# One table fewer by one-hot picks in the seventh block of a recommendation tower

## The chip, the core and the metric

The kernel runs on one core of a Trainium2 chip. The metric is the device time of one execution in microseconds. TensorE (PE) does matmuls and transposes, VectorE (DVE) and ScalarE (ACT) move and convert data, GpSimd (POOL) issues the gathers, SyncE (SP) issues the plain transfers. The five run side by side and meet at semaphores.

## The reference

For 2048 samples it looks up 26 embedding rows of 128 numbers, takes all pair products, and feeds a small network:

```python
e = jnp.stack([tbl_0[ids[:, 0]], ..., tbl_25[ids[:, 25]]], axis=1)     # 2048 x 26 x 128
sd = jnp.einsum('bfd,bd->bf', e, dense)
ss = jnp.einsum('bfd,bgd->bfg', e, e)
z = jnp.concatenate([dense, sd, ss[:, iu, ju]], axis=1)                # iu, ju: upper triangle
h = jnp.concatenate([z, dense], axis=1)
h = jnp.maximum(h @ W_top1 + b_top1, 0.0)
h = jnp.maximum(h @ W_top2 + b_top2, 0.0)
y = h @ W_top3
```

The tables have 1000, 1250, 12500 or 125000 rows. Everything is float32.

## The kernel before

The samples are cut into 16 tiles of 128, two tiles to a block, so there are eight blocks. A tile needs 27 vectors per sample (the dense one and 26 embeddings) with the feature dimension on the partitions. An embedding comes there in one of two ways.

**Gather and turn.** GpSimd issues one indirect DMA per tile and table (line 489), which brings 128 rows of 128 numbers into rows_in. The vectors of a tile stand in groups of four, the first of them the dense one, which SyncE loads; rows_in is a ring of eight groups. A group's number of gathers is so three in the first and four in the next three; the fifth holds what is left. TensorE transposes the group's members into turn_ps (turn(), line 511) once all its gathers have landed, and ACT copies them out into vecs (line 866). Below, (13, 3) is the turn of tile 13, group 3, counted from 0. GpSimd goes through tiles and groups in order and waits only for room in the ring.

**Pick.** Nine small tables (HOT, all of 1000 or 1250 rows) lie in SBUF as a high and a low half, in chunks of 125 rows: eight chunks for 1000 rows, ten for 1250. For a block of 256 samples DVE compares the ids with the row numbers (line 732) and makes a one-hot matrix for up to four chunks at once; TensorE multiplies each chunk's high half (line 528) and low half (line 530) with it. One such pair of matmuls is a step, or pick. Two tables are a unit, the ninth one by itself another; ACT copies a finished unit into picked (line 843) and from there into vecs for each tile (place_picked(), line 881). SyncE loads the ids of each unit, spread over all partitions (load_ids(), line 423). HOT_TABLES says how many of the nine are picked in each block; the others are gathered there.

**What sets the order.** The program writes the order of every engine out by hand. Each tile has four bursts of pair products (products(), line 547), and between(t, i) lists what follows burst i of tile t, here written (t, i) in brackets with the word burst: picks for the block ahead, turns of the next tile, and the layers of an earlier group. steps_after(t, i) is the number of picks done by then: a straight run through each block's steps, one block ahead of the tile. The order of the last tiles comes from ending(). ending() places the turns of tile 14 and 15 by itself; the turns of tile 13 stand in the bursts of tile 12, and so on back: TURN_AFTER = [0, 1, 1, 2, 3, 3] says after which burst.

The lines that the change touches through HOT_TABLES:

```python
units = [(n, range(i, min(i + 2, HOT_TABLES[n]))) for n in range(BLOCKS) for i in range(0, HOT_TABLES[n], 2)]
...
for t in range(TILES):
    arrive = [0] + [f + 1 for f in range(F) if f not in HOT[:HOT_TABLES[t // BLOCK]]]
    members.append([arrive[g:g + GATHER_GROUP] for g in range(0, len(arrive), GATHER_GROUP)])
```

and the gather's loop on GpSimd:

```python
for t in range(TILES):
    for g, group in enumerate(members[t]):
        k = group_at[t] + g
        if k >= E_RING:
            pool.wait_ge(turned, k - E_RING + 1)
        ...                            # one indirect DMA for each member but the dense one
```

Of the kernel before, what the change touches and what calls it, by code (L numbers as in the profile page):

```python
# [49 lines left out]
ACT_LOADS = [0, 2, 4]  # L50

HOT = [0, 7, 8, 10, 15, 22, 23, 24, 6]
HOT_TABLES = [8, 8, 9, 8, 9, 9, 9, 8]
GROUPS = [2, 2, 2, 2, 2, 2, 2, 1, 1]
KR, KR_A = 125, 112

# [12 lines left out]
def dlrm_kernel(nc, dense, ids, id_columns, tables, w1, b1, w2, b2, w3, out):  # L69
# [13 lines left out]
    BLOCKS = TILES // BLOCK  # L83
    assert len(HOT_TABLES) == BLOCKS and max(HOT_TABLES) == NH
    chunks = [tables[f].shape[0] // KR for f in HOT]
# [6 lines left out]

    units = [(n, range(i, min(i + 2, HOT_TABLES[n]))) for n in range(BLOCKS) for i in range(0, HOT_TABLES[n], 2)]
    UNITS = len(units)
# [19 lines left out]
# [3 lines that stand above are left out]
# [20 lines left out]
    def steps_after(t, i):  # L137

        b = t * BURSTS + i + 1
        if b <= RAMP:  # L140
            x = b * (PER_BLOCK + RAMP)
        else:
            x = RAMP * (RAMP + PER_BLOCK) + RAMP * (b - RAMP) * (FLAT - RAMP - PER_BLOCK) // (FLAT - RAMP)
        n, k = divmod(x + RAMP, RAMP * PER_BLOCK)
        here, then = steps_to[units_to[min(n + 1, BLOCKS)]], steps_to[units_to[min(n + 2, BLOCKS)]]
        return here + (then - here) * k // (RAMP * PER_BLOCK)
# [22 lines left out]
    late = {part: [] for part in ("layer1", "layer2", "layer3")}  # L169
    for i in range(HOT_TABLES[1], NH):  # L170
        after[0, 1 + 2 * (i - HOT_TABLES[1])] += [("table", i, 0)]
    after[2, 0] += [("w1_add", 0, 0)]
# [82 lines left out]
    def at_first():  # L255

        out = []
        n = steps_after(0, -1)
        table_after = {chunk_at[i] - 3 * HOT_WIDE: i for i in range(2, HOT_TABLES[1])}
        assert max(table_after) < n  # L260
# [728 lines left out]
```

How the kernel before makes its waits and increments, by code:

```python
        def wait_taken(eng, number):  # L366
            eng.wait_ge(bank_taken[number % 2], number // 2 + 1)
# [39 lines left out]
        @block.sync  # L408
# [3 lines left out]
            def load_dense(t):  # L412
                k = group_at[t]
                if k >= E_RING:
                    sp.wait_ge(turned, k - E_RING + 1)
                sp.dma_start(rows_in[:, k % E_RING, 0, :],
                             dense.rearrange("(p t) d -> t p d", t=TILES)[t]).then_inc(dense_landed[t % 2], 16)
# [1 line left out]
            def load_ids(u):  # L419
                if u >= ID_RING:
                    sp.wait_ge(hot_made, hots_to[u - ID_RING + 1])
                m = len(units[u][1])
                sp.dma_start(id_rows[:, u % ID_RING, 0:m * WIDE].rearrange("p (m n) -> p m n", m=m),
                             unit_ids(u).unsqueeze(0).to_broadcast([P, m, WIDE])
                             ).then_inc(id_rows_landed[u % ID_RING], 16)
# [4 lines left out]
            load_ids(1)  # L430
            load_table(sp, 3)
            load_ids(2)
            load_table(sp, 5)
            load_table(sp, 6)
            load_dense(1)
            load_table(sp, 7)
            load_ids(3)
            for i in range(HOT_TABLES[1], NH):
                if room_of[i] in room_of[:i]:
                    sp.wait_ge(table_lo, lows_to[1 + max(k for k in range(i) if room_of[k] == room_of[i])])
                load_table(sp, i)
            load_ids(4)
            sp.dma_start(w1_dense[:, :], w1[0:D, :]).then_inc(weights_landed, 16)
```

## Time and profile before

| | us |
|---|---|
| median of 3 runs | 393.08 |
| lowest and highest | 391.75, 395.89 |
| the profiled execution | 393.58 |
| its span in the trace | 391.9 |
| TensorE busy in it | 361.8 |
| GpSimd busy in it | 265.4 |

The span is the time from the first to the last instruction that the profiler records, so 393.58 holds 1.7 us that lie around it. Starts in the rows count from the span's start. In the merged timeline a row can stand for several instructions, with their number behind an x; a matmul's time is from its start to its modelled end, so the starts of neighbours say more of the pace than the durations.

### The profile page before, as it was taken

To read this page: it belongs to the slowest core of one execution; us is meant where nothing else is said; L and a number is where in the kernel's file an instruction comes from. 1 tells how busy PE (TensorE), PEld (TensorE's weight loads), DVE (VectorE), ACT (ScalarE), POOL (GpSimd) and SP (SyncE) were. 2 spreads that over 40 slices of the span, in tenths; PEclk is the share of its full clock that TensorE was granted. 3 is DMA by queue.
4 is the path that set the end of the run, shared out by engine and by line. 5 is a ranking of instruction groups with operands and counts; after the bars stand their busy time and mean duration, and the time that the engine had idled before them with its cause. 6 is when DMAs were issued, how large, how long until landed. Compare 5 with 4: busy or idle time off the path is not lost.

```text
span 391.9 us, 14013 instructions
## 1 busy us (share of the span) xinstructions
PE 361.8 (92%) x6239; PEld 329.2 (84%) x6239; DVE 227.2 (58%) x326; ACT 182.3 (46%) x512; POOL 265.4 (68%) x288
## 2 busy tenths in 40 slices
PE   0777879999999999999999999999999999998986
PEld 0767868999899999889989998999899888877976
DVE  2999757899846598346754485447444763112031
ACT  3586462536235263344625372537254726336332
POOL 3777777777777777777777777777777777772000
PEclk9989978999999999999999999999999999999699
DMA  7999754343444342343333223222532222111000
GB/s 202 245 254 252 145 106 93 89 124 93 105 95 98 74 94 72 84 88 85 82 78 82 84 83 90 69 83 63 112 69 74 64 58 55 53 51 28 2 3 1
DMA packets 24554, 36.07 MB, mean 92 GB/s; under 512 B 6892, under 2 KB 18284, under 8 KB 24496
## 3 DMA queue, kind: packets, MB, share of 16 engines
q0 software_dynamic: 8960, 18.37, 18.3%
q1 hardware_dynamic: 15074, 15.29, 17.9%
q10 hardware_dynamic: 462, 1.54, 1.4%
q8 instruction: 49, 0.80, 0.8%
q14 instruction: 9, 0.07, 0.1%
HBM read 35.16 MB, written 0.01 MB: 90 GB/s over the span
## 4 chain that ended last, share of the span: by engine, by line
PE 76%; POOL 7%; issue 5%; DMA 4%; ACT 4%; DVE 3%; SPq 1%; DVEq 0%
PE pick_ps L528 16%; PE pick_ps L530 14%; PE gram_ps L547 11%; PE mlp_ps L595 9%; PE turn_ps L511 9%; POOL rows_in L489 7%; PE mlp_ps L611 6%; DMA vecs<-tbl 3%; PE mlp_ps L591 3%; PE mlp_ps L576 3%; PE mlp_ps L564 2%; DVE tab_lo L720 1%; PE mlp_ps L622 1%; DVE hots L732 1%; ACT tab_hi L827 1%
## 5 line engine op out<-in xcount | busy, mean ns | idle before, releaser
L489 POOL DMA_INDIRECT rows_in<-tbl,ids_sb x280 | 264.6, 945 | 89.6 <-issue 82.9
L732 DVE TENSOR_TENSOR hots<-id_rows,row_of 125x1024 fp32r<-125x1024 int32 (+1 forms) x148 | 169.2, 1174 | 91.5 <-PE pick_ps L530 88.0
L528 PE MATMUL pick_ps<-hots,tab_hi 125*128 125x256 f32 x568 | 159.4, 314 | 17.2 <-DVE hots L732 16.9
L530 PE MATMUL pick_ps<-hots,tab_lo 125*128 125x256 f32 x568 | 145.3, 288 | 0.0
L528 PEld LDWEIGHTS pick_ps<-hots,tab_hi 125*128 125x128 f32 x568 | 111.5, 196 | 23.0 <-issue 18.5
L530 PEld LDWEIGHTS pick_ps<-hots,tab_lo 125*128 125x128 f32 x568 | 111.9, 197 | 0.8
L866 ACT COPY vecs<-turn_ps 128x128 f32<-128x128 f32 (+3 forms) x144 | 61.8, 513 | 62.4 <-PE turn_ps L511 60.9
L547 PEld LDWEIGHTS gram_ps<-vecs 128*26 128x26 f32 x4096 | 44.1, 103 | 16.7 <-issue 5.8
L547 PE MATMUL gram_ps<-vecs 128*26 128x26 f32 x4096 | 53.1, 191 | 5.1 <-issue 2.7
L511 PE MATMUL turn_ps<-ident,rows_in 128*128 128x128 f32 x296 | 49.8, 288 | 3.1 <-issue 2.1
L595 PE MATMUL mlp_ps<-pairs_col,w_pairs 117*128 117x256 f32 (+1 forms) x192 | 45.5, 375 | 0.0
L595 PEld LDWEIGHTS mlp_ps<-pairs_col,w_pairs 117*128 117x128 f32 x192 | 36.1, 199 | 4.5
L511 PEld LDWEIGHTS turn_ps<-ident,rows_in 128*128 128x128 f32 x296 | 33.0, 143 | 4.2 <-issue 1.6
L905 ACT ACTIVATE hidden<-mlp_ps,b_sb 128x256 f32<-128x256 f32 (+1 forms) x32 | 14.8, 461 | 38.1 <-PE mlp_ps L595 38.1
L843 ACT COPY picked<-pick_ps 128x512 f32<-128x512 f32 (+1 forms) x36 | 20.4, 565 | 25.3 <-PE pick_ps L530 24.9
L743 DVE COPY gram<-gram_ps 128x416 f32<-128x416 f32 x32 | 18.7, 585 | 21.3 <-PE gram_ps L547 15.4
L611 PE MATMUL mlp_ps<-hidden,w_sb 128*128 128x256 f32 (+1 forms) x144 | 30.8, 358 | 0.2 <-ACT hidden L924 0.2
L881 ACT COPY vecs<-picked 128x128 f32<-128x128 f32 (+2 forms) x83 | 30.0, 526 | 0.1
L695 ACT COPY pairs_row<-mlp_ps 64x104 f32<-64x104 f32 (+20 forms) x128 | 26.6, 208 | 5.4 <-PE mlp_ps L564 4.1
L611 PEld LDWEIGHTS mlp_ps<-hidden,w_sb 128*128 128x128 f32 x144 | 24.0, 190 | 2.6 <-issue 0.3
L695 DVE COPY pairs_row<-mlp_ps 64x72 f32<-64x72 f32 (+9 forms) x80 | 16.3, 204 | 12.3 <-PE mlp_ps L564 11.5
L864 ACT COPY dense_col<-turn_ps 128x128 f32<-128x128 f32 x16 | 4.2, 266 | 40.1 <-PE turn_ps L511 40.1
(54 smaller groups left out, 177.9 us busy)
## 6 DMA issues: line engine op xcount, KB each, us to landing
id_rows<-id_columns SPq DMA_DIRECT2D x32, 256.0 KB
rows_in<-tbl,ids_sb POOLq DMA_INDIRECT x280
rows_in<-dense SPq DMA_DIRECT2D x16, 64.0 KB
vecs<-tbl SPq DMA_DIRECT2D x2, 448.0 KB
w_pairs<-W_top SPq DMA_DIRECT2D x3, 234.0 KB
w_pairs<-tbl SPq DMA_DIRECT2D x1, 560.0 KB
hidden<-tbl SPq DMA_DIRECT2D x1, 560.0 KB
w_sb<-W_top SPq DMA_DIRECT2D x1, 512.0 KB
```

Of the source, the lines that this page charges most:

```text
L489: nc.gpsimd.indirect_dma_start(rows_in[:, k % E_RING, i, :], None, tables[f], bass.IndirectOffsetOnAxis(ap=ids_sb[:, t * F + f:t * F + f + ...
L511: mm = nc.tensor.transpose(turn_ps[:, i * P:(i + 1) * P], rows_in[:, k % E_RING, i, :], ident[:, :])
L528: nc.tensor.matmul(out, tab_hi[0:KR, chunk_at[i] + c, :], hots[0:KR, a % HOT_RING, k, :], start=(c == 0), stop=False)
L530: mm = nc.tensor.matmul(out, tab_lo[0:KR, chunk_at[i] + c, :], hots[0:KR, a % HOT_RING, k, :], start=False, stop=(c == chunks[i] - 1))
L547: mm = nc.tensor.matmul(gram_ps[h][QUAD * j:QUAD * j + C, q * C:(q + 1) * C], flat[:, s * V + 1:(s + 1) * V], flat[:, s * V:s * V + C], st ...
L595: mm = nc.tensor.matmul(mlp_ps[b][:, 0:n], w1_pairs[0:PC, c, m * P:(m + 1) * P], pairs_col[0:PC, c, 0:GROUPS[g], :, :].rearrange("p k j q ...
L611: mm = nc.tensor.matmul(mlp_ps[b][:, 0:n], w2_sb[:, k, m * P:(m + 1) * P], h1[:, k, hid(g):hid(g) + n], start=(k == 0), stop=(k == M1 - 1))
L695: op = copy(pairs_row[0:w, :, first_pair[f]:first_pair[f] + C - f], src[:, :, f:C])
L732: nc.vector.tensor_tensor(hots[0:KR, a % HOT_RING, 0:w, :], id_rows[0:KR, u % ID_RING, at:at + WIDE].unsqueeze(1).to_broadcast([KR, w, WIDE]),
L843: nc.scalar.copy(picked[:, n % PICK_RING, a:b + 1:max(1, b - a), :], pick_ps[u % 2][:, 0:len(pair) * WIDE].rearrange("p (m n) -> p m n", n ...
L866: op = nc.scalar.copy(slot[:, :, pos:pos + n], turn_ps[:, i * P:(i + n) * P].rearrange("p (v s) -> p s v", v=n))
L881: op = nc.scalar.copy(slot_vecs(t)[:, :, pos:pos + m], picked[:, n % PICK_RING, at:at + m, k * P:(k + 1) * P].rearrange("p v s -> p s v"))
```

## The change

The seventh block (tiles 12 and 13) takes eight tables by picks in place of nine. HOT[8] is table 6, with 1250 rows; in tiles 12 and 13 its rows are gathered. The number of members of a tile there goes from 18 to 19, still five groups. Every list that is built from HOT_TABLES (units, steps, members, the plan of picks) follows.

```diff
 HOT = [0, 7, 8, 10, 15, 22, 23, 24, 6]
-HOT_TABLES = [8, 8, 9, 8, 9, 9, 9, 8]
+HOT_TABLES = [8, 8, 9, 8, 9, 9, 8, 8]
 GROUPS = [2, 2, 2, 2, 2, 2, 2, 1, 1]
```

## Rows read from the trace of the kernel before

**Rows 1.** The page: section 1, and line 732 of section 5.

```profile
PE 361.8 (92%) x6239; PEld 329.2 (84%) x6239; DVE 227.2 (58%) x326; ACT 182.3 (46%) x512; POOL 265.4 (68%) x288
...
L732 DVE TENSOR_TENSOR hots<-id_rows,row_of 125x1024 fp32r<-125x1024 int32 (+1 forms) x148 | 169.2, 1174 | 91.5 <-PE pick_ps L530 88.0
```

**Rows 2.** One line's instructions, line 489: ns min/median/max, then its waits (us, times).

```profile
L489 POOL DMA_INDIRECT rows_in<-tbl,ids_sb x280: 940/945/1097, 6.2 to 354.9; - x140
...
  issue: 82.9, 272
...
  PE turn_ps L511: 2.1, 7
```

**Rows 3.** Who waited for whom, TensorE, 230 to 320 us: total, times, longest.

```profile
PE turn_ps L511 <- DMA rows_in<-tbl,ids_sb: 0.3, 1, 0.3
```

**Rows 4.** The chain of waits, 300 to 315 us: start us, us, what.

```profile
307.42 2.38 DMA rows_in<-tbl,ids_sb
309.80 0.24 issue
310.04 0.66 PE turn_ps L511 x4
```

**Rows 5.** Timeline of TensorE, merged: turns (line 511) and what follows one.

```profile
290.76 0.66 PE L511 MATMUL turn_ps<-ident,rows_in 128*128 128x128 f32 x4
...
295.36 0.44 PE L511 MATMUL turn_ps<-ident,rows_in 128*128 128x128 f32 x2
...
306.97 0.60 PE L511 MATMUL turn_ps<-ident,rows_in 128*128 128x128 f32 x4
307.40 0.60 PE L564 MATMUL mlp_ps<-ident,gram 128*128 128x128 f32 x4
...
313.46 0.44 PE L511 MATMUL turn_ps<-ident,rows_in 128*128 128x128 f32 x2
...
342.46 0.49 PE L511 MATMUL turn_ps<-ident,rows_in 128*128 128x128 f32 x3
```

**Rows 6.** Timeline of TensorE: two picks one behind the other.

```profile
311.75 0.28 PE L528 MATMUL pick_ps<-hots,tab_hi 125*128 125x256 f32 x1
...
311.99 0.28 PE L528 MATMUL pick_ps<-hots,tab_hi 125*128 125x256 f32 x1
```

**Rows 7.** Windows: us, busy us by engine (instructions), granted clock, DMA share, GB/s.

```profile
290.00:295.00 5.00, 4.98 (x133) 4.46 (x127) 2.05 (x4) 2.79 (x8) 3.78 (x5) 1.00 0.56 114
296.00:306.00 10.00, 10.00 (x191) 9.27 (x189) 4.98 (x12) 5.28 (x18) 7.55 (x8) 1.00 0.21 57
```

**Rows 8.** Timeline of GpSimd: start us, us, engine, line, what, idle before.

```profile
286.19 0.94 POOL L489 DMA_INDIRECT rows_in<-tbl,ids_sb  x1 [0.30 <-issue]
...
303.67 0.94 POOL L489 DMA_INDIRECT rows_in<-tbl,ids_sb  x1 [0.30 <-issue]
...
308.67 0.94 POOL L489 DMA_INDIRECT rows_in<-tbl,ids_sb  x1 [0.30 <-issue]
...
312.42 0.94 POOL L489 DMA_INDIRECT rows_in<-tbl,ids_sb  x1 [0.30 <-issue]
```

**Rows 9.** Windows, around two falls of the clock; columns as in rows 7.

```profile
20.00:23.00 3.00, 0.73 (x7) 0.55 (x5) 2.63 (x4) 2.97 (x6) 2.28 (x3) 1.00 1.05 252
23.50:26.50 3.00, 2.96 (x15) 2.70 (x13) 3.00 (x5) 2.11 (x4) 2.09 (x4) 0.50 1.05 246
...
357.80:364.50 6.70, 4.97 (x33) 4.10 (x33) 2.01 (x10) 4.65 (x18) 0.00 (x0) 1.00 0.00 0
364.80:371.40 6.60, 6.60 (x32) 6.54 (x33) 0.87 (x3) 1.39 (x3) 0.00 (x0) 0.50 0.01 2
```

**Rows 10.** Timeline of TensorE: picks at the lower clock.

```profile
58.61 0.41 PE L528 MATMUL pick_ps<-hots,tab_hi 125*128 125x256 f32 x1
...
59.04 0.41 PE L528 MATMUL pick_ps<-hots,tab_hi 125*128 125x256 f32 x1
```

## The prediction

> **What bounds the kernel now.** I read the page first. TensorE is busy for 92% of the span [rows 1], so dropping work from it looks like a plain gain. But GpSimd shows 68%, and its work can't be packed denser: the view of the gather line explains the rest, 280 gathers of 945 ns each with a gap of 0.30 us "issue" between two of them (82.9 us over 272), almost never held by the ring (2.1 us in all, and those gaps are the same 0.30 us) [rows 2]. So GpSimd is saturated from 6.2 us to the last gather at 354.9 us, at (354.9 - 6.2) / 279 = 1.25 us for each. TensorE is as saturated: between 230 and 320 us it waits for one thing, and that one thing is a gather [rows 3]. The chain of waits shows where: the gather issued at 307.42 takes 2.38 us to land, 0.24 us pass, and the transposes of line 511 start at 310.04 [rows 4]. Two engines run at one pace and touch at 310 us. The question is whether the change takes work from the one that is late there.
>
> **Which turn that is.** Counting back 35 gathers from the last one (tiles 14 and 15 have 18 each, 36 together) puts the first of tile 14 at about 311.1, so the last two of tile 13 are at 308.67 and 309.92 and the one at 307.42 is the last of its fourth group: turn (13, 3). Behind it (13, 4) starts at 313.46 [rows 5]. I do the same count for the turns before it. From tile 14 on the slack is large: the last gather of (14, 4) starts 18 x 1.25 before the last of all, at 332.4, and TensorE comes to that turn at 342.46 [rows 5].
>
> **The change part by part.** Table 8 of HOT has 1250 rows, so 10 chunks, each two matmuls over 256 columns.
>
> Taken off TensorE: 10 picks. One pick, from one L528 start to the next, is 311.99 - 311.75 = 0.24 us [rows 6], so 2.4 us. Where do they go? The plan of steps_after() spreads a block's steps over the two tiles ahead of it: with 66 steps in place of 76, the ten missing ones lie in bursts (8,2) to (11,0), one or two to a burst, and the bursts of tiles 12 and 13 keep their 6 or 7 picks. All of the 2.4 us comes before turn (12, 1), none behind it.
>
> Taken off others: three one-hot compares on DVE (1.2 us each [rows 1]), one copy of L843 and two pieces of L881 on ACT, one id load. In 296 to 306 us DVE is busy 4.98 and ACT 5.28 of 10 us [rows 7], and no wait of TensorE between 230 and 320 names them [rows 3], so these count 0. If that cover were gone they could only help, by parts of a microsecond.
>
> Added: one gather in tile 12 and one in tile 13, 1.25 us each [rows 2]. Group counts stay at five (19 members in place of 18), the fifth having three members and not two, so the ring and the semaphore counts keep their shape. Each gather queued behind the first extra one is 1.25 us later, behind the second 2.5 us. One transpose more in turn (12, 4) and in (13, 4): four take 307.40 - 306.97 = 0.43 us [rows 5], so 0.11 us each. Their copies out are a part of a copy ACT makes anyway: 0.
>
> Now TensorE against GpSimd, turn by turn. "Ready" is TensorE without waiting; a gather serves its turn 2.38 + 0.24 = 2.62 us after its start [rows 4], and the gather starts stay on the same 1.25 us grid [rows 8].
> - (12, 3): it was at 290.76; ready at 290.76 - 2.4 = 288.4. Its last gather stays at 286.19, served at 288.8. Wait 0.4, now 2.0 ahead of before.
> - (12, 4): ready at 293.4. Its last gather is now the one at 289.93, served at 292.5. No wait, then 0.1 for the transpose: 1.9 ahead.
> - (13, 2): ready at 306.97 - 1.9 = 305.1. Last gather now at 303.67, served at 306.3. Wait 1.2, 0.7 ahead.
> - (13, 3): it held 0.3 of waiting [rows 3], so ready at 310.04 - 0.3 - 0.7 = 309.0. Last gather now at 308.67, served at 311.3. Wait 2.3: 1.25 behind.
> - (13, 4): ready at 313.46 + 1.25 = 314.7. Its last gather is now at 312.42 (309.92 plus two), served at 315.0. Wait 0.3: 1.6 behind, and the transpose makes it 1.7.
>
> Behind that nothing of TensorE's work changed. Turn (14, 4) is served at 332.4 + 2.6 = 335.0 and had 7.4 us to spare, against 2.5. The profiled execution took 393.58 us; 393.58 + 1.7 = 395.3. It lies 0.50 over the median of 393.08, so the forecast for the median is 394.8 us, 0.4% more. The 2.4 us saved turn into waiting, and the slower pace of GpSimd is what is left.
>
> Unknown costs. The landing: the chain shows one only, 2.38 us, for the gather that decides before, so I take it for all. No row excludes a shorter one for another gather down to GpSimd's own 0.94 (served after 1.18 us): then (13, 2) doesn't wait, (13, 3) starts at 309.85 and (13, 4) at 313.6, and the end is 0.3 us late and not 1.7. For a longer one: the last id load is the one disturbance: in 290 to 295 the DMA share is 0.56 against 0.21 [rows 7]. SyncE issues it when a hot_made count allows, at the same place of the pick order as before, so it stays near 290 and meets the gather at 289.93, which now belongs to (12, 4). If that gather lands even 2.4 us later, TensorE waits 1.5 us there and as much less at (13, 2) and (13, 3), with the same end. Were it to lie on the gather at 312.42 instead, the end moves by up to the same 2.4 us; I take 0, since the load would have to be some 20 us late; the range holds it (397.2). The Trainium skill, DMA: Bandwidth & Descriptors, section SWDGE vs HWDGE vs iDMA, says that software- and hardware-generated transfers feed different internal queues of one DMA engine, served in turn. By that rule a gather beside an id load lands late and one without it doesn't; for the sum both give 1.7 us as long as the load is at 290, and the share of 0.56 agrees that both are carried at once.
>
> **Rivals.**
> *The new wait costs the clock as well.* The rows show the granted clock falling from 1.0 (2.4 GHz) to 0.5 (1.2 GHz) for 3 to 7 us after stretches in which TensorE was much idle: busy 0.73 of 3.00 us, then 0.50 in 23.5 to 26.5, and busy 4.97 of 6.70 us, then 0.50 in 364.8 to 371.4 [rows 9]. At that level a pick takes 59.04 - 58.61 = 0.43 us [rows 10] against 0.24, so 6.6 us of it lose 6.6 x (1 - 0.24/0.43) = 2.9 us. The change puts 1.2 + 2.3 us of idle time into 305 to 311.3, as much as stood before either fall (2.3 of 3.0 us and 1.7 of 6.7 us). If the clock falls there the time is 394.8 + 2.9 = 397.7 us, slower by 1.2%. Against it: the idle time comes in pieces with full work between. It decides as soon as one such stretch of 5 us or more follows the new waits (5 x 0.44 = 2.2 us, 397.0).
> *The picks are the bound and the gathers are hidden anyway.* Then 2.4 - 0.2 = 2.2 us are gained: 390.9. For it: TensorE's 92% and only 0.3 us of waiting for a gather. Against it: that wait sits behind every dropped pick, and GpSimd has no gap to draw the two gathers from. It would need gathers that land over 3 us sooner at (13, 3).
> *Gathers land sooner than the one shown.* The short end worked out above: 393.08 + 0.3 = 393.4. For it: the one landing shown was the one that made TensorE wait, so it may be a slow one. Against it: GpSimd's 0.94 us only makes the transfer, and none of it can be on its way in no time.
>
> **How the numbers follow.** Forecast (GpSimd's pace, 394.8, itself 394.0 to 395.9): 0.57. Clock also falls, 397.7: 0.22. Landing sooner, 393.4: 0.12. Picks bound, 390.9: 0.06. Something else: 0.03. The runs of before spread from 391.75 to 395.89, so a median may stand a microsecond off. I take 392.4 to 398.0, which leaves out the gain and the upper tail of the clock case. About 1%, 3.9 us, is what a measurement of this kernel can tell from no change: faster means under 389.2, which no case reaches (0.03 for the unknown); slower means over 397.0, most of the clock case and a little of the forecast's tail, 0.22; the rest, 0.75, is within.
>
> **What the profile of after would show.** Right: the last gather starts near 357.4, TensorE's waits for rows_in between 285 and 316 us sum to some 4 us where 0.3 stood, the turn of tile 13 with three transposes starts near 315, and the span ends 1.7 us later; the matmuls of lines 528 and 530 are 558 each where 568 stood. Step of the clock: a stretch at 0.50 between 310 and 320 or not. Wrong: no wait for rows_in (then the picks were the bound), the last gather at 354.9 (then GpSimd had room), or a wait at a turn of tile 14.

## The result and the profile after

Over 22 runs each the changed kernel took 395.38 us (median, 392.85 to 398.05) and the kernel before 392.48 us (390.89 to 395.89). The ratio is 1.0063, 95% interval 1.0043 to 1.0083, so 2.5 us slower (1.7 to 3.3). The ratio compares all the runs; the two medians alone lie 2.9 us apart. The forecast was 1.7 us more. The profiled execution of the changed kernel took 394.26 us, its span 392.5 us, against 393.58 and 391.9 before.

The page of the changed kernel, section 1 and the pick's line of section 5, beside [rows 1]:

```profile
PE 358.0 (91%) x6221; PEld 324.4 (83%) x6221; DVE 224.4 (57%) x323; ACT 181.8 (46%) x507; POOL 267.2 (68%) x290
...
L528 PE MATMUL pick_ps<-hots,tab_hi 125*128 125x256 f32 x558 | 156.0, 313 | 16.6 <-DVE hots L732 16.2
```

TensorE was busy for 3.8 us less than before (361.8) and the kernel got longer. The gather line of the changed kernel (ns min/median/max, first and last start, then what ended its waits), beside [rows 2]:

```profile
L489 POOL DMA_INDIRECT rows_in<-tbl,ids_sb x282: 940/944/1097, 6.1 to 357.1; - x141
...
  issue: 82.9, 272
...
  PE turn_ps L511: 2.7, 9
```

Two gathers more, the same pace: (357.1 - 6.1) / 281 = 1.25 us each, and the last starts 2.2 us later. TensorE's waits between 230 and 320 us in the changed kernel, beside [rows 3]:

```profile
PE turn_ps L511 <- DMA rows_in<-tbl,ids_sb: 4.7, 6, 1.4
```

0.3 us in one place has become 4.7 us in six. The places, from TensorE's timeline of the changed kernel (turns (11,3), (12,3), (12,4), (13,2), (13,3), (13,4) and (14,0); in square brackets the idle time before), beside [rows 5]:

```profile
269.01 0.66 PE L511 MATMUL turn_ps<-ident,rows_in 128*128 128x128 f32 x4 [1.21 <-DMA rows_in<-tbl,ids_sb]
...
288.53 0.66 PE L511 MATMUL turn_ps<-ident,rows_in 128*128 128x128 f32 x4 [0.26 <-DMA rows_in<-tbl,ids_sb]
...
293.69 0.55 PE L511 MATMUL turn_ps<-ident,rows_in 128*128 128x128 f32 x3 [0.48 <-DMA rows_in<-tbl,ids_sb]
...
306.73 0.66 PE L511 MATMUL turn_ps<-ident,rows_in 128*128 128x128 f32 x4 [1.06 <-DMA rows_in<-tbl,ids_sb]
...
310.94 0.66 PE L511 MATMUL turn_ps<-ident,rows_in 128*128 128x128 f32 x4 [1.40 <-DMA rows_in<-tbl,ids_sb]
...
314.71 0.55 PE L511 MATMUL turn_ps<-ident,rows_in 128*128 128x128 f32 x3 [0.28 <-DMA rows_in<-tbl,ids_sb]
...
329.42 0.60 PE L511 MATMUL turn_ps<-ident,rows_in 128*128 128x128 f32 x4
```

(13,4), now with three transposes, starts at 314.71 where it stood at 313.46. The chain of waits of the changed kernel behind it (start us, us, what), beside [rows 4]:

```profile
311.88 0.30 issue
312.19 2.46 DMA rows_in<-tbl,ids_sb
314.65 0.06 issue
314.71 0.55 PE turn_ps L511 x3
...
321.55 0.79 issue
```

GpSimd's chain now runs to the gather at 312.19 (312.42 was the figure of the forecast), which lands after 2.46 us (2.38 before). From there on TensorE is 2.1 us behind the kernel before. Its timeline before at the same two places, (14,0) and a gap inside the pair products ahead of it:

```profile
320.31 0.59 PE L547 MATMUL gram_ps<-vecs 128*26 128x26 f32 x47 [0.36 <-issue]
...
327.36 0.60 PE L511 MATMUL turn_ps<-ident,rows_in 128*128 128x128 f32 x4
```

329.42 - 327.36 = 2.06 us: 1.25 to the start of (13,4), 0.11 for the transpose, 0.79 - 0.36 = 0.43 because that gap inside the products was longer here, and 0.3 in smaller pieces. The granted clock stood at 1.00 from 255 to 330 us, so no stretch at 0.50 followed the waits in this execution; the window behind the last of them:

```profile
312.00:320.00 8.00, 7.72 (x225) 6.68 (x227) 5.35 (x7) 1.03 (x3) 5.99 (x7) 1.00 0.22 54
```

At the end of the span only 0.6 us are left. The windows of the changed kernel at the end (us, busy us of PE, PEld, DVE, ACT, POOL with instructions, granted clock, DMA share, GB/s), beside [rows 9]:

```profile
364.80:368.00 3.20, 2.77 (x22) 2.63 (x23) 0.77 (x3) 1.17 (x5) 0.00 (x0) 0.98 0.00 0
368.10:371.30 3.20, 3.20 (x17) 3.20 (x16) 0.00 (x1) 1.02 (x2) 0.00 (x0) 0.50 0.00 0
371.50:375.00 3.50, 3.50 (x149) 3.34 (x148) 0.59 (x1) 1.44 (x4) 0.00 (x0) 1.00 0.02 5
```

The granted clock was 0.50 from 364.8 to 371.4 before and only from 368.1 to 371.3 here. How much of the span is spent at the lower clock differs between executions of one kernel (the mean granted clock of the 22 runs lies between 0.970 and 0.991), which is why the ratio of many runs is the better number.

### The profile page after: what moved, and what is told of

It reads as the page before. It is cut to its first block, busy times and chain, and to the rows that moved or that the text cites. A ratio compares the mean times of both kernels' runs of the same rounds, so it can differ in the third digit from the quotient of the medians.

```text
span 392.5 us, 13967 instructions
## 1 busy us (share of the span) xinstructions
PE 358.0 (91%) x6221; PEld 324.4 (83%) x6221; DVE 224.4 (57%) x323; ACT 181.8 (46%) x507; POOL 267.2 (68%) x290
## 4 chain that ended last, share of the span: by engine, by line
PE 72%; POOL 9%; DMA 7%; ACT 5%; issue 4%; DVE 2%; SPq 1%; DVEq 0%
PE pick_ps L528 15%; PE pick_ps L530 13%; PE gram_ps L547 10%; PE mlp_ps L595 9%; POOL rows_in L489 9%; PE turn_ps L511 8%; PE mlp_ps L611 5%; PE mlp_ps L591 4%; DMA vecs<-tbl 3%; DMA rows_in<-tbl,ids_sb 3%; PE mlp_ps L576 3%; PE mlp_ps L564 2%; PE mlp_ps L622 1%; DVE hots L732 1%; DVE tab_lo L720 1%
## 5 line engine op out<-in xcount | busy, mean ns | idle before, releaser
L732 DVE TENSOR_TENSOR hots<-id_rows,row_of 125x1024 fp32r<-125x1024 int32 (+1 forms) x145 | 166.0, 1177 | 89.4 <-PE pick_ps L530 84.6
L528 PE MATMUL pick_ps<-hots,tab_hi 125*128 125x256 f32 x558 | 156.0, 313 | 16.6 <-DVE hots L732 16.2
L530 PE MATMUL pick_ps<-hots,tab_lo 125*128 125x256 f32 x558 | 142.0, 287 | 0.0
L528 PEld LDWEIGHTS pick_ps<-hots,tab_hi 125*128 125x128 f32 x558 | 108.7, 195 | 23.1 <-issue 19.3
L530 PEld LDWEIGHTS pick_ps<-hots,tab_lo 125*128 125x128 f32 x558 | 109.3, 196 | 0.8
L757 DVE COPY pairs_col<-mlp_ps 117x256 f32<-117x256 f32 (+1 forms) x24 | 9.8, 406 | 22.1 <-PE mlp_ps L576 21.9
```

The source lines that it names most:

```text
L528: nc.tensor.matmul(out, tab_hi[0:KR, chunk_at[i] + c, :], hots[0:KR, a % HOT_RING, k, :], start=(c == 0), stop=False)
L530: mm = nc.tensor.matmul(out, tab_lo[0:KR, chunk_at[i] + c, :], hots[0:KR, a % HOT_RING, k, :], start=False, stop=(c == chunks[i] - 1))
L732: nc.vector.tensor_tensor(hots[0:KR, a % HOT_RING, 0:w, :], id_rows[0:KR, u % ID_RING, at:at + WIDE].unsqueeze(1).to_broadcast([KR, w, WIDE]),
```

## The experiments

The theory is that GpSimd's gathers form one chain from the start to the turns at 310 us, that the change makes this chain two links longer, and that TensorE's saved picks only become waiting. The rivals: picks bound the kernel; the trade costs in itself (transposes, copies, the order); tiles 12 and 13 are a crowded place; waiting costs the clock. Each ratio is to the kernel before, run on the same chip beside it.

**One half of the change each.** The picks dropped without gathering:

```diff
-HOT_TABLES = [8, 8, 9, 8, 9, 9, 9, 8]
+HOT_TABLES = [8, 8, 9, 8, 9, 9, 8, 8]
-    arrive = [0] + [f + 1 for f in range(F) if f not in HOT[:HOT_TABLES[t // BLOCK]]]
+    arrive = [0] + [f + 1 for f in range(F) if f not in HOT[:[8, 8, 9, 8, 9, 9, 9, 8][t // BLOCK]]]
```

> The ten picks of the seventh block's ninth table are dropped, and nothing is gathered in their place, so feature 6 of tiles 12 and 13 is left with old values. Theory (GpSimd's pace sets the turns at 310 us): the gathers stand as before, the dropped 2.4 us turn into waiting at (12,3) to (13,3), so the time is that of before, 392.5 us, ratio 1.000 (0.998 to 1.002). Rival (TensorE's work is the bound): 2.4 us less, 390.1 us, ratio 0.994. Rival (waiting costs the clock): up to 394, with more falls of the granted clock than before.

Measured: 393.65 us, ratio 1.0030 (1.0002 to 1.0057). 2.4 us of TensorE's work are gone and nothing is gained, rather 1 us is lost. That rules out the picks as the bound: the whole interval lies above 1, and the gain would have been 0.994. The chain of waits of this kernel between 262 and 275 us shows one of the costs:

```profile
264.27 6.50 DMA rows_in<-tbl,ids_sb
270.77 0.46 issue
271.23 0.63 PE turn_ps L511 x4
```

Its windows over the next microseconds:

```profile
270.00:273.00 3.00, 1.87 (x14) 1.56 (x14) 0.99 (x3) 2.34 (x7) 2.10 (x3) 0.99 0.20 56
273.00:276.20 3.20, 3.20 (x76) 2.92 (x75) 2.32 (x2) 0.47 (x1) 2.58 (x3) 0.50 0.21 59
```

And SyncE's timeline:

```profile
263.60 0.37 SPq L423 DMA_DIRECT2D id_rows<-id_columns  x1
```

The last gather of (11,3) took 6.50 us to land; SyncE had issued an id load 0.7 us ahead of it. TensorE, now early, ran into that, was busy 1.87 of 3.00 us, and the granted clock then stood at 0.50 for 3.2 us.

The gathers added, all picks kept (the added gather goes to a free place of the fifth group):

```diff
+    EXTRA = {group_at[t] + len(members[t]) - 1: n for t, n in {12: 1, 13: 1}.items()}
...
+        ring_rows[k % E_RING] += EXTRA.get(k, 0)
...
+                    for _ in range(EXTRA.get(k, 0)):
+                        nc.gpsimd.indirect_dma_start(
+                            rows_in[:, k % E_RING, 3, :], None, tables[6],
+                            bass.IndirectOffsetOnAxis(ap=ids_sb[:, t * F + 6:t * F + 7], axis=0),
+                        ).then_inc(landed[k % E_RING], 16)
```

> All nine tables are picked as before, and one more gather stands behind the fifth group of tiles 12 and 13, into a free place of the ring; the turns wait for it, nobody reads it. Theory: GpSimd is 1.25 us later at (13,3) and 2.5 us later at (13,4); the turn at (13,4) starts near 315.0 where it stood at 313.5, so 1.6 us more, 394.1 us, ratio 1.004, nearly the time of the changed kernel though no pick was dropped. Rival (the extra transposes, copies or the other order of picks cost the time): 392.5, ratio 1.000.

Measured: 394.92 us, ratio 1.0066 (1.0037 to 1.0095), the changed kernel's 1.0063 over again without a pick dropped, a table moved or a transpose added. The turns (13,3) and (13,4) in its timeline:

```profile
310.21 0.66 PE L518 MATMUL turn_ps<-ident,rows_in 128*128 128x128 f32 x4 [0.36 <-DMA rows_in<-tbl,ids_sb]
...
313.97 0.44 PE L518 MATMUL turn_ps<-ident,rows_in 128*128 128x128 f32 x2 [0.27 <-DMA rows_in<-tbl,ids_sb]
```

(13,4) was expected near 315.0 and starts at 313.97. In this execution GpSimd's first gather starts at 5.38 us where it was 6.22 before, and the gather that (13,4) waits for at 311.48, not 312.42. So the profile shows the wait, and the size is to be read from the twelve runs: 2.6 us (1.5 to 3.7) for an expected 1.6.

**GpSimd relieved.** One gather left out in each of tiles 4 to 7, in the kernel before and in the changed one (the place keeps old rows):

```diff
+    SKIP = {group_at[t] + 2 for t in (4, 5, 6, 7)}
...
+        ring_rows[k % E_RING] -= k in SKIP
...
-                        if pos == 0:
+                        if pos == 0 or (k in SKIP and i == 3):
```

> The kernel before with one gather left out in each of tiles 4 to 7 (the place in the ring keeps old rows, their turns are still made), so GpSimd is 5 us earlier from tile 8 on. Theory: TensorE loses its one wait of 0.3 us at (13,3) and is bound by its own work alone: 392.2 us, ratio 0.999.

Measured: 391.24 us, ratio 0.9973 (0.9943 to 1.0002). No wait for rows_in is left between 255 and 320 us. The expectation was 0.999, within the interval.

> The changed kernel with the same four gathers left out. Theory: with GpSimd 5 us earlier no turn waits for a gather, and the change shows what its picks are worth: 2.4 us less 0.2 for two transposes, so 2.2 us less than the kernel before with the same relief, 390.0 us, ratio to the kernel before 0.994. Rival (the change costs something in TensorE's order, ACT's copies or the clock, apart from the gathers): it stays at or above the relieved kernel before, 392.2 or more.

Measured: 389.90 us, ratio 0.9932 (0.9906 to 0.9958). The same ten picks that cost 2.5 us with a saturated GpSimd now gain 0.41% or 1.6 us against the relieved kernel before (2.2 expected; the means of the two sets of twelve runs differ by 1.9 us, 0.6 to 3.1, so that it gains is clear and how much is not). A price of the trade by itself that would eat the gain is ruled out. One wait that was not expected is left: the last gather of (13,4) starts at 306.55 and takes 3.21 us to land. TensorE's waits for a gather in 255 to 320 us, in the relieved changed kernel:

```profile
PE turn_ps L513 <- DMA rows_in<-tbl,ids_sb: 0.7, 1, 0.7
```

**Where the gathers stand.** The two unread gathers of above, put into tiles 4 and 5:

```diff
-    EXTRA = {group_at[t] + len(members[t]) - 1: n for t, n in {12: 1, 13: 1}.items()}
+    EXTRA = {group_at[t] + len(members[t]) - 1: n for t, n in {4: 1, 5: 1}.items()}
```

> The kernel before with the two unread gathers put into tiles 4 and 5, where every turn has 7 us or more to spare, and all nine tables picked. Theory (one chain of gathers from the start to 310 us): both (13,3) and (13,4) are served 2.5 us later wherever the gathers are put, so +2.2 to +2.5 us, 394.8 us, ratio 1.006, with waits at (13,2) and (13,3). Rival (what counts is a crowd of gathers and transfers in tiles 12 and 13 itself): 392.4, ratio 1.000.

Measured: 396.28 us, ratio 1.0099 (1.0064 to 1.0134, six runs). Two gathers 170 to 200 us ahead of the turn where it counts cost no less than two in tiles 12 and 13. The crowd in tiles 12 and 13 is ruled out. The loss of 3.9 us (2.5 to 5.3) is more than the 2.2 to 2.5 expected. Its turns (13,2), (13,3), (13,4) and (14,0):

```profile
307.42 0.66 PE L518 MATMUL turn_ps<-ident,rows_in 128*128 128x128 f32 x4 [0.32 <-DMA rows_in<-tbl,ids_sb]
...
311.45 0.66 PE L518 MATMUL turn_ps<-ident,rows_in 128*128 128x128 f32 x4 [1.22 <-DMA rows_in<-tbl,ids_sb]
...
316.04 0.66 PE L518 MATMUL turn_ps<-ident,rows_in 128*128 128x128 f32 x2
...
331.11 0.60 PE L518 MATMUL turn_ps<-ident,rows_in 128*128 128x128 f32 x4
```

(13,3) is 1.4 us behind the kernel before. 2.5 was expected, and GpSimd's first gather starts at 5.34 here, 0.9 us sooner than before, which takes as much off it. (13,4) is 2.6 us behind, and it waits for no gather. The window behind the wait at (13,3) shows where the rest comes from:

```profile
313.40:316.60 3.20, 3.20 (x74) 2.64 (x73) 1.22 (x1) 0.00 (x0) 2.29 (x4) 0.51 0.17 42
```

The granted clock was about half for 3.2 us, and from (13,3) to (13,4) it took 4.59 us where it took 3.42 before: 1.2 us more. This is the prediction's rival of the clock, at the very place, in another kernel. (14,0) is 3.75 us behind; the gap in the products ahead of it, 0.4 us before, is 1.1 us here.

The same trade of a table, one block later:

```diff
-HOT_TABLES = [8, 8, 9, 8, 9, 9, 9, 8]
+HOT_TABLES = [8, 8, 9, 8, 9, 9, 9, 7]
```

> HOT_TABLES [8, 8, 9, 8, 9, 9, 9, 7]: the same trade of ten picks for two gathers as in the change, one block later. The two gathers lie behind (13,4), in tiles 14 and 15 whose turns had 7 us and more to spare; by the plan of bursts 6 of the 10 picks go before turn (13,3) and are lost in waiting, 4 go behind it. Theory: 4 x 0.24 less two transposes of 0.11, so 0.7 us less, 391.7 us, ratio 0.998. Rival (the trade itself costs, wherever it is made): +1.6 us or more, ratio 1.004 and above. Rival (picks are the bound): -2.2 us, ratio 0.994.

Measured: 392.25 us, ratio 0.9965 (0.9943 to 0.9987): faster, by 1.4 us (0.5 to 2.2; 0.7 was expected). In the profile TensorE waits 3.2 us for gathers up to (13,3), which starts at 309.90 (310.04 before), and the granted clock falls behind that wait as well:

```profile
312.00:315.20 3.20, 3.19 (x75) 2.51 (x73) 2.02 (x2) 1.32 (x5) 2.29 (x4) 0.50 0.15 42
```

So (14,0) starts at 328.40, 1.0 us later than before, and the gain comes behind it: the span ends 0.7 us sooner. Part of that can be the clock, granted at 0.91 on average from 357 to 375 us where it was 0.81 before. So the runs show that the kernel is faster, and how much of it comes from the picks behind the turn is open.

The change, with the table picked in the fourth block instead:

```diff
-HOT_TABLES = [8, 8, 9, 8, 9, 9, 9, 8]
+HOT_TABLES = [8, 8, 9, 9, 9, 9, 8, 8]
```

> HOT_TABLES [8, 8, 9, 9, 9, 9, 8, 8]: the ninth table is gathered in the seventh block and picked in the fourth, so TensorE has as many picks as before. GpSimd has two gathers fewer in tiles 6 and 7 and one more each in tiles 12 and 13: (13,3) is served 1.25 us earlier than before, (13,4) at the same time. Theory: the change costs nothing once GpSimd's place in its chain is kept: 392.3 us, ratio 0.999 (0.996 to 1.001). Rival (gathers in tiles 12 and 13 cost by themselves): as the changed kernel, ratio 1.006.

Measured: 392.84 us, ratio 0.9997 (0.9965 to 1.0028). The seventh block is that of the changed kernel, and with GpSimd relieved of two gathers in tiles 6 and 7 the loss is gone. Between 230 and 320 us TensorE waits for nothing.

Both together, HOT_TABLES = [8, 8, 9, 9, 9, 9, 8, 7]:

> HOT_TABLES [8, 8, 9, 9, 9, 9, 8, 7]: both of the last two together. GpSimd 1.25 us earlier at (13,3), even at (13,4), and ten picks fewer than before, 4 of them behind the turn. Theory: up to 1.25 us of the six picks before the turn count as well, so 0.7 to 2.0 us less, 391.0 us, ratio 0.9965. Rival (trade costs wherever made): 1.000 or more.

Measured: 391.18 us, ratio 0.9963 (0.9940 to 0.9985). With 0.9965 for the plain later trade these two beat the kernel before, and so the changed one; they can't be told from each other.

**GpSimd started sooner.** The ids of tiles 0 and 1 as a load of their own, the rest behind load_ids(1), and GpSimd waits for the rest at tile 2:

```diff
-            sp.dma_start(ids_sb[:, :], ids.rearrange("(p t) f -> p (t f)", t=TILES)).then_inc(ids_landed, 16)
+            all_ids = ids.rearrange("(p t) f -> p (t f)", t=TILES)
+            sp.dma_start(ids_sb[:, 0:2 * F], all_ids[:, 0:2 * F]).then_inc(ids_landed, 16)
...
+            sp.dma_start(ids_sb[:, 2 * F:], all_ids[:, 2 * F:]).then_inc(rest_landed, 16)
...
+                if t == 2:
+                    pool.wait_ge(rest_landed, 16)
```

> The changed kernel, with the ids of tiles 0 and 1 loaded by a small transfer of their own ahead of the rest, so that GpSimd can start its first gather sooner than at 6.2 us. A 64 KB gather landed after 2.4 us, so the small load may land 2 to 3 us earlier than the 208 KB one. Theory (one chain of gathers from its first start to the turns at 310 us): all gathers 2.5 us earlier, (13,4) served near 312.5 and the change's 1.7 us and more are gone: 392.9 us, ratio to the kernel before 1.000 (0.998 to 1.002). Rival (the start of the chain doesn't matter, tiles 12 and 13 do): 1.006 as the changed kernel.

Measured: 393.01 us, ratio 1.0000 (0.9970 to 1.0030). The time came out as expected, though the start moved less than I had put in. GpSimd's timeline and, below it, from TensorE's, the turns (13,3), (13,4) and (14,0) of this kernel:

```profile
4.54 1.10 POOL L494 DMA_INDIRECT rows_in<-tbl,ids_sb  x1 [2.89 <-DMA ids_sb<-ids]
```

```profile
309.35 0.65 PE L516 MATMUL turn_ps<-ident,rows_in 128*128 128x128 f32 x4 [0.72 <-DMA rows_in<-tbl,ids_sb]
...
313.09 0.55 PE L516 MATMUL turn_ps<-ident,rows_in 128*128 128x128 f32 x3 [0.24 <-DMA rows_in<-tbl,ids_sb]
...
326.97 0.60 PE L516 MATMUL turn_ps<-ident,rows_in 128*128 128x128 f32 x4
```

The first gather starts at 4.54 in place of 6.1, 1.6 us sooner, and (13,4) starts 314.71 - 313.09 = 1.6 us sooner: the chain carries it over 300 us without loss. Not all of the 1.6 us need be owed to the split: in the ten kernels without it the first gather of the profiled execution starts anywhere from 5.16 to 6.22, in the four with it from 4.52 to 5.18.

> The same split load in the kernel before. Theory: as with four gathers left out (ratio 0.9973): TensorE is then bound by its own work, a small gain of up to 1 us, 391.9 us, ratio 0.998 (0.996 to 1.000).

Measured: 393.72 us, ratio 1.0026 (0.9990 to 1.0062): no gain, a miss. The profiled execution has its first gather at 5.1, 1.1 us sooner than before, and no wait at (13,3). Its first turn starts at 31.80 where it stood at 28.07, and so it is in all four kernels with the split load (30.3 to 31.8, against 28.1 to 29.9 in the ten without). It looks as if the second transfer for the ids delayed the loads that the first picks need, but no run shows that, and by turn (8,1) nothing of it is left (205.67, 205.80 before). Why the gain did not come stays open.

> HOT_TABLES [8, 8, 9, 8, 9, 9, 9, 7] and the split load. Theory: with GpSimd 2.5 us ahead all ten picks taken off the last block count, not only the four behind turn (13,3): 2.2 us less than early_before, 389.8 us, ratio 0.992 (0.990 to 0.995). Rival (the start of the chain doesn't matter): 0.9965 as without the split load.

Measured: 392.00 us, ratio 0.9964 (0.9926 to 1.0003), not the 0.992 expected and no better than without the split. Its first gather starts at 5.18, 0.9 us sooner than without the split and not 2.5.

HOT_TABLES = [8, 8, 9, 8, 9, 9, 8, 7] with the split load:

> HOT_TABLES [8, 8, 9, 8, 9, 9, 8, 7] and the split load: twenty picks fewer and four gathers more than before. Theory: the two gathers in tiles 12 and 13 use up the 2.5 us, (13,4) is served about when it was before, (13,3) 1.25 us sooner; only the picks behind the turn count in full: 0.7 to 2 us less than before, 391.0 us, ratio 0.9965, no better than early_last7.

Measured: 392.25 us, ratio 0.9979 (0.9945 to 1.0013), in line with what was expected, though too wide to tell it from no gain.

## Why the prediction was right, and where it was off

**The bound, and the place.** Right. Two engines at one pace touching at (13,3) was the reading of [rows 2 to 4]; gathers_only gives the whole loss without touching TensorE's work, picks_only gives none of the gain, and the relieved pair turns the same change into a gain. gathers_early and swap show that it is the whole chain of gathers that counts and not their place in it.

**The picks taken off.** Right. Seven of the ten dropped picks lie between turns (8,1) and (11,2): the trace has 90 picks there before and 83 after. From the one turn's start to the other's it was 62.2 us before and 61.0 after (205.80 to 268.03, 204.05 to 265.00), and over the profiles of four kernels with those picks (before, relief_before, gathers_only, early_before) 62.4 us on average, of four without (after, relief_after, picks_only, early_after) 60.6: 1.9 us, or 0.27 each, near the 0.24 of [rows 6]. They were lost in waiting further on.

**Turn by turn.** Expected starts of (12,3), (13,2), (13,3), (13,4): 288.8, 306.3, 311.3, 315.0; measured 288.53, 306.73, 310.94, 314.71. Expected waits 0.4, 1.2, 2.3, 0.3; measured 0.26, 1.06, 1.40, 0.28. (This execution was by chance 1.75 us ahead of the one before at (8,1), 204.05 against 205.80, ahead of any dropped pick; that too went into waiting.) (12,4) waits 0.48 us where none was expected. From 285 to 316 us that makes 3.5 us for "some 4"; the 4.7 us shown above hold the wait at (11,3) besides. The wait at (13,3) is 0.9 us shorter than forecast: 0.4 of it because (13,2) is that much later than forecast, and 0.4 because the gather is there that much sooner.

**The step that failed** is the sentence on the last id load as "the one disturbance". The id load before it counts as well. SyncE's timeline of the changed kernel has it at 261.60:

```profile
261.60 0.37 SPq L423 DMA_DIRECT2D id_rows<-id_columns  x1
```

The last gather of (11,3) fell beside it. The chain of waits of the changed kernel there:

```profile
264.74 4.22 DMA rows_in<-tbl,ids_sb
269.01 0.66 PE turn_ps L511 x4
```

4.22 us to land, and a wait of 1.21 us at a turn that I had not put in the list. By the prediction's own account it doesn't move the end, since a wait at (11,3) only makes those at (13,2) and (13,3) shorter, but it belongs to the places where TensorE falls idle. The Trainium skill, DMA: Bandwidth & Descriptors, section SWDGE vs HWDGE vs iDMA, says that the two kinds of transfer share a DMA engine in turn; 4.22 and 6.50 us beside an id load against 2.46 us without one agree with it. They are not the whole story: in picks_only the gather at 306.73 took 4.01 us, in the relieved changed kernel the one at 306.55 took 3.21, each with the last id load issued over 15 us before. No run shows why.

**The size.** 1.7 us forecast, 2.5 us measured (1.7 to 3.3), so the forecast lies at the edge of the interval. Up to (13,4) the terms held within 0.4 us: it starts 1.25 us later, for 1.6 forecast. Behind it I had "nothing changed" but one transpose, and the profile has another 0.7 us up to (14,0), 0.43 of it in the gap inside the products. That is not owed to the change as far as the runs show: from (13,4) to (14,0) it took 13.90 us before, 14.71 in the changed kernel, and 13.88 in early_after, with the same picks, order and transposes as the changed one.

The clock is the other candidate. It stood a little lower on average: 0.980 over the 22 runs of the changed kernel, 0.984 over 35 runs of the kernel before. That is 2 x 0.004 x 392 = 3 us more at the lower level; at 0.44 us lost for each, as the forecast had it for picks, up to 1.4 us. picks_only, which waits as well, stood at 0.979 and the relieved changed kernel at 0.986, but swap and early_before, which wait for no gather between 255 and 320 us, stood at 0.981 and 0.982. No run changed the clock alone, so what makes up the 0.8 us stays open.

**The rivals.** Picks as the bound: ruled out by picks_only. Gathers landing sooner: the one at (13,4) took 2.46 us. The clock: no stretch at 0.50 between 310 and 320 in the profile of the changed kernel, so there it did not happen. But it happens in other kernels. Of the fourteen profiles five have a fall of the clock between 255 and 330 us (picks_only, gathers_early, last7, swap_last7, early_last7b), and all five have waits for gathers there; the three that wait for none (relief_before, swap, early_before) have no fall. Whether the runs of the changed kernel that were not profiled have such falls is not shown.

## What to carry to other kernels

When two engines are both saturated and meet at one place, work taken from one and given to the other must be priced by the pace of the receiver: here 2.2 us of TensorE's time were bought with 2.5 us of GpSimd's. Look for the last place where the two touch; the same trade with its gathers behind it gained 1.4 us, with its gathers ahead of it lost 2.5. An engine that shows 68% busy can be the full one, if its idle time is a fixed gap behind each of its instructions.

## What the runs showed of the hardware

A gather that GpSimd issued took 0.94 us of it (940 to 1097 ns over 282 of them) and a gap of 0.30 us behind, 1.25 us in all from one to the next. Landing took 2.4 to 2.6 us in most places where a chain of waits shows it, 3.1 to 4.0 us in four kernels (picks_only, relief_after, swap_last7, early_last7b) at 306 to 311 us where no id load was near, and 4.2 to 6.5 us beside an id load of 256 KB.

The row of 64 small matmuls at 320 us has a gap that waits for nothing the profile shows: 0.36 us before and in early_after, 0.79 in the changed kernel, 0.80 in swap though its turns are no later than before, 1.11 in gathers_early. No run shows its cause.

A wait of 1 to 2 us was in some cases followed by the lower clock. In picks_only the granted clock was 0.50 from 273.0 to 276.2 after a wait of 1.13 us, in gathers_early 0.51 from 313.4 to 316.6 after one of 1.22, in last7 0.50 from 312.0 to 315.2 after one of 1.96. In others it wasn't: in the changed kernel it stayed at 1.00 after waits of 1.21, 1.06 and 1.40 us.
